# Second routing stage of a two-layer decoder: one power for two normalisations, rows made by ScalarE, expert weights prepared one stage earlier

**Trace summary.** How to read it: one execution, slowest core, us unless ns; L and a number is a source line. 1 busy time by engine, 2 the same in 40 slices (tenths; PEclk the granted TensorE clock), 3 DMA queues, 4 the chain that set the end, 5 groups by cost and what they waited for, 6 DMA issues and landing times. The chain is left out here.

```text
span 4462.3 us, 72667 instructions
## 1 busy us (share of the span) xinstructions
PE 3672.8 (82%) x22760; PEld 2244.3 (50%) x22761; DVE 3389.9 (76%) x5197; ACT 2640.9 (59%) x4951; POOL 1400.4 (31%) x1075
## 2 busy tenths in 40 slices
PE   1598998669786977999999999999999997593279
PEld 1133333348456973555555555555555554283268
DVE  5799999777443435898999999999898997676723
ACT  1666766435224756777777777777777774250045
POOL 1177777655471013110112121111221100153533
PEclk9899999865678986888898989888888888655589
DMA  1000000233212220000000000000000000421222
GB/s 47 0 1 0 0 0 0 90 86 124 66 64 62 67 76 12 6 10 7 10 10 11 6 11 10 9 7 10 11 10 6 10 3 10 167 57 43 87 83 68
DMA packets 172664, 151.60 MB, mean 34 GB/s; under 512 B 21834, under 2 KB 147547, under 8 KB 171876
## 3 DMA queue, kind: packets, MB, share of 16 engines
q1 hardware_dynamic: 158532, 117.77, 8.8%
q0 software_dynamic: 13824, 29.98, 2.2%
HBM read 88.47 MB, written 59.72 MB: 33 GB/s over the span
## 5 line engine op out<-in xcount | busy, mean ns | idle before, releaser
L2237 DVE COPY_PREDICATED at_tab<-at_bit,at_tab 128x1040 f32<-128x1040 int16 (+5 forms) x384 | 837.9, 2182 | 37.5 <-issue 0.5
L478 POOL TENSOR_TENSOR sc_drive<-sc_num,sc_wx 128x1024 f32<-128x1024 f32 x128 | 456.2, 3564 | 180.4 <-DVE sc_wx L497 111.4
L1906 PE MATMUL at_pa<-at_qz,at_kf 32*128 32x512 f32 x512 | 309.1, 955 | 9.7 <-ACT at_th L2058 4.0
L502 DVE TENSOR_TENSOR_SCAN sc_h<-sc_decay,sc_drive 128x1024 f32<-128x1024 f32 x128 | 292.0, 2281 | 5.6 <-POOL sc_drive L478 5.6
L2120 ACT ACTIVATE at_pr<-at_at,at_mx 128x128 f32<-128x128 f32 x1024 | 271.8, 417 | 31.4 <-DVEq L2227 24.5
L1832 POOL DMA_INDIRECT at_yt<-ys,at_from_row x136 | 268.6, 1975 | 60.5 <-issue 60.5
L2073 ACT ACTIVATE at_vint<-at_pa,at_cols 128x512 int32<-128x512 f32 x256 | 176.1, 688 | 178.1 <-PE at_pa L1915 177.6
L1846 POOL TENSOR_TENSOR at_xb<-at_x_in,at_bo 128x512 f32<-128x512 f32 x16 | 50.3, 3144 | 732.5 <-DVEq L2221 732.5
L1915 PEld LDWEIGHTS at_pa<-at_tri,at_th 128*128 128x128 f32 x2048 | 247.1, 194 | 48.2 <-issue 29.7
L1588 ACT ACTIVATE f_hid<-f_pf,f_ws 128x128 f32<-128x128 f32 x840 | 240.6, 369 | 45.9 <-PE f_pf L1541 45.7
L1944 PE MATMUL at_at<-at_over,all_ident 128*128 128x512 f32 x512 | 262.0, 593 | 2.7 <-DVEq L2255 2.6
(11 more groups left out here) (342 smaller groups left out, 8158.3 us busy)
## 6 DMA issues: line engine op xcount, KB each, us to landing
x<-m_x_in SPq DMA_DIRECT2D x48, 256.0 KB, 2.5
m_x_in<-x SPq DMA_DIRECT2D x48, 256.0 KB, 3.7
f_xr<-xs SPq DMA_DIRECT2D x76, 129.0 KB, 2.1
f_xr<-xs SPq DMA_DIRECT2D x140, 64.0 KB, 1.8
ys<-f_yo SPq DMA_DIRECT2D x136, 64.0 KB, 1.6
r_x_in<-x SPq DMA_DIRECT2D x32, 256.0 KB, 2.7
W_wt<-in_l0f_cat SPq DMA_DIRECT2D x1, 4624.0 KB, 16.9
W_wt<-in_l1f_cat SPq DMA_DIRECT2D x1, 4624.0 KB, 15.8
```

What stands on the lines that cost most here:

```text
L478: pool.tensor_tensor(drive[:, s], num[:, s], wx[:, s], ALU.mult).then_inc(drive_done, 1)
L502: dve.tensor_tensor_scan(h[:, :], decay[:, n % 2], drive[:, n % 2], 0.0, ALU.mult, ALU.add)
L1906: pe.matmul(pa[:, n % 2].rearrange("p (h q) -> p h q", h=HG), kf[own, c[2], tok_of(c)], qz[own, c[2], :, tok_of(c)], start=True, stop=True ...
L2237: dve.copy_predicated(tab[:, c, :, 0:n], bit[:, k % 2, :, 0:n], tab[:, c, :, 1 << k:W])
```

**Old kernel.**

- median of 3 runs: 4461.04 us (4460.84 to 4462.08)
- profiled execution: 4464.12 us, span 4462.3 us
- VectorE busy: 3389.9 us (76%)
- TensorE busy: 3672.8 us (82%)
- ScalarE busy: 2640.9 us (59%)
- GpSimd busy: 1400.4 us (31%)

**Task.**

```python
x = x + _L1_ffn_ref(_layernorm(x), ...)

def _L1_ffn_ref(input_features, centroids, ln_g, ln_b, w1, b1, w2, b2):
    x = input_features.reshape(-1, Df)
    aff = x @ centroids.T
    assign = jnp.argmax(aff, axis=1)
    order = jnp.argsort(assign)
    xs = x[order]
    es = assign[order]
    alpha = jax.nn.sigmoid(jnp.take_along_axis(aff[order], es[:, None], axis=1))
    y = jnp.zeros_like(xs)
    for e in range(nE):                                   # 8 experts
        h = _layernorm(xs, ln_g[e], ln_b[e])              # eps 1e-5
        h = jax.nn.relu(h @ w1[e].T + b1[e])
        ye = xs + h @ w2[e].T + b2[e]
        y = y + jnp.where((es == e)[:, None], ye, 0.0)
    out_sorted = alpha * y + (1.0 - alpha) * xs
    return out_sorted[inv]
```

**Change tried.** Three things change in the second layer; the first layer's routing keeps its arithmetic. The weights are prepared in `phase_mlstm`: the biases and gains are loaded beside the weights, TensorE forms the products of two experts in each of steps 10 to 13 of the first pass, and VectorE scales two experts in each of steps 14 to 17. In `phase_route` the second norm is no longer computed from the once normalised tokens: its spread is taken from the first variance v as v (1 + 1e-5) + 1e-10, and one GpSimd power on 8 columns gives both roots. And the twice normalised row is made by ScalarE straight from the input, as x times the second root plus a shift that VectorE forms.

```diff
 phase_mlstm
+            def expert_bias(e):
+                pe.wait_ge(s["ln_loaded"], 32)
+                pe.wait_ge(s["ahead_loaded"], 16 * len(ahead))
+                for f in range(FT):
+                    last = pe.matmul(bank_a[:, 0, e * FT + f:e * FT + f + 1], wt[:, e, f * P:(f + 1) * P], ln_b[:, e:e + 1],
+                                     start=True, stop=True)
+                last.then_inc(s["w_bias"], 1)
...
+                if experts and 10 <= k < 14:
+                    expert_bias(2 * k - 20)
+                    expert_bias(2 * k - 19)
...
+            def scale_expert(e):
+                if e == 0:
+                    dve.wait_ge(s["w_bias"], E)
+                    dve.tensor_tensor(wt[:, :, F:F + FT], wt[:, :, F:F + FT],
+                                      bank_a[:, 0, 0:E * FT].rearrange("p (e f) -> p e f", e=E), ALU.add)
+                dve.tensor_scalar(wt[:, e, 0:F], wt[:, e, 0:F], ln_g[:, e:e + 1], None, ALU.mult)
...
+                if experts and 14 <= k < 18:
+                    scale_expert(2 * k - 28)
+                    scale_expert(2 * k - 27)
 phase_route, load
+                    if not routed:
+                        sp.wait_ge(s["raised"], g - 2)
 phase_route, GpSimd
+                    if not routed:
+                        pool.wait_ge(s["raised"], 2 * b + 2)
...
-                    ln_rstd(pool, spread[:, g % 2], const["minus_half"], rstd[:, g % 2])\
+                    ln_rstd(pool, spread[:, g % 2], minus_half[:, :], rstd[:, g % 2])\
                         .then_inc(s["rstd_done"], 1)
-                if not routed and 0 <= i + 2 < G:
-                    g = i + 2
-                    pool.wait_ge(s["stats2_done"], g + 1)
-                    ln_rstd(pool, spread2[:, g % 2], const["minus_half"], rstd2[:, g % 2])\
-                        .then_inc(s["rstd2_done"], 1)
 phase_route, ScalarE
+            def raise_rows(g):
+                act.wait_ge(s["shifted"], g + 1)
+                for t in range(T):
+                    last = act.activation(row_of(g)[:, t, 0:D], x_in[:, g % 3, t, :], ACT.Identity,
+                                          scale=rstd[:, g % 2, T + t:T + t + 1], bias=shift[:, g % 2, t:t + 1])
+                last.then_inc(s["raised"], 1)
+
             for i in steps:
+                if not routed and 0 <= i + 2 < G:
+                    raise_rows(i + 2)
 phase_route, VectorE
-                dve.wait_ge(s["w_bias"], 1)
-                dve.tensor_tensor(wt[:, :, F:F + FT], wt[:, :, F:F + FT],
-                                  pk[:, 256:256 + E * FT].rearrange("p (e f) -> p e f", e=E), ALU.add)
-                for e in range(E):
-                    dve.tensor_scalar(wt[:, e, 0:F], wt[:, e, 0:F], ln_g[:, e:e + 1], None, ALU.mult)
...
+                if not routed and g >= 2:
+                    dve.wait_ge(s["raised"], g - 1)
+                ln_stats(dve, x_in[:, g % 3], stats[:, g % 2], mean_var[:, g % 2], const["eps5"], spread[:, g % 2, 0:T])
+                if not routed:
+                    dve.tensor_scalar(spread[:, g % 2, T:], mean_var[:, g % 2, :, 1], 1.0 + 1e-5, 1e-10, ALU.mult, ALU.add)
...
+                dve.scalar_tensor_tensor(shift[:, g % 2], mean_var[:, g % 2, :, 0], -1.0, rstd[:, g % 2, T:], ALU.mult, ALU.mult)
                 ln_apply(dve, xf[:, g % 2], x_in[:, g % 3], mean_var[:, g % 2], rstd[:, g % 2])
                 dve.drain().then_inc(s["normed"], 1)
-                ln_stats(dve, xf[:, g % 2], stats2[:, g % 2], mean_var2[:, g % 2], const["eps5"], spread2[:, g % 2])
+                dve.sem_inc(s["shifted"], 1)
                 dve.tensor_tensor(row_of(g)[:, :, D:2 * D], x_in[:, g % 3], xf[:, g % 2], ALU.add)
...
-            def normalise_again(g):
-                dve.wait_ge(s["rstd2_done"], g + 1)
-                ln_apply(dve, row_of(g)[:, :, 0:D], xf[:, g % 2], mean_var2[:, g % 2], rstd2[:, g % 2])
-                dve.drain()
```

More of the change, by code:

```diff
@@ L521, in _, with phase_mlstm @@
             chunks(dve, chunk)
-def phase_mlstm(nc, w, tag, x, ctx, out, const, eps, ahead, context, scan_out=None):
+def phase_mlstm(nc, w, tag, x, ctx, out, const, eps, ahead, context, scan_out=None, experts=None):
     SCALE = float(DH) ** -0.5
@@ L541, in phase_mlstm @@
         first = scan_out is not None
+        if experts:
+            wt, layer = experts
+            ln_g, ln_b = ph.sb("ln_g", [D, E]), ph.sb("ln_b", [D, E])
         c_in = ph.sb("c_in", [P, NC, T, D]) if first else None
@@ L580, in phase_mlstm @@
                     "q_turned", "c_turned", "c_copied", "q_kept", "c_kept", "gates_in", "forget_done", "log_done",
-                    "msum_done", "parts_done", "turned_back", "u_ready", "floor_done", "d_ready", "exp_done", "q_ready", "c_done", "pv_done", "h_read", "squared", "inputs_in", "c_stored",
+                    "msum_done", "parts_done", "turned_back", "u_ready", "floor_done", "d_ready", "exp_done", "q_ready", "c_done", "pv_done", "h_read", "squared", "inputs_in", "c_stored", "ln_loaded", "w_bias",
                     "sq_done", "hrstd_done", "summed")
@@ L650, in _ @@
                         sp.dma_start(to, frm).then_inc(s["ahead_loaded"], 16)
+                    if experts:
+                        sp.dma_start(ln_g[:, :], layer["ln_g"]).then_inc(s["ln_loaded"], 16)
+                        sp.dma_start(ln_b[:, :], layer["ln_b"]).then_inc(s["ln_loaded"], 16)
                 if g >= 1 and scan_out is not None:
@@ L1077, in phase_route @@
             cent = ph.sb("cent", [D, E])
-            ln_g = ph.sb("ln_g", [D, E])
-            ln_b = ph.sb("ln_b", [D, E])
             ids = ph.sb("ids", [P, S], I32)
@@ L1089, in phase_route @@
         stats, mean_var = ph.sb("stats", [P, 2, T, 6]), ph.sb("mean_var", [P, 2, T, 2])
[L1090 to L1093, removed]
+        NR = T if routed else 2 * T
+        rstd, spread = ph.sb("rstd", [P, 2, NR]), ph.sb("spread", [P, 2, NR])
+        minus_half, shift = ph.sb("minus_half", [P, NR]), ph.sb("shift", [P, 2, T])
         score = ph.sb("score", [P, T, E])
@@ L1119, in phase_route @@
         sent = [ph.sem(f"sent{k}") for k in range(4)]
-        s = ph.sems("w_loaded", "x_used", "stats_done", "rstd_done", "stats2_done", "rstd2_done", "normed", "turned", "kept",
+        s = ph.sems("w_loaded", "x_used", "stats_done", "rstd_done", "half_set", "shifted", "raised", "normed", "turned", "kept",
                     "r_ready", "r_kept", "scored", "score_read", "top_done", "exp_done", "hot_done", "ranked", "placed",
@@ L1129, in phase_route @@
         else:
-            loads += [(cent[:, :], w["cent"]), (ln_g[:, :], w["ln_g"]), (ln_b[:, :], w["ln_b"]), (ids[:, :], w["ids"]),
+            loads += [(cent[:, :], w["cent"]), (ids[:, :], w["ids"]),
                       (pad[:, RW - 1:RW].bitcast(I32), w["no_row"])]
@@ L1133, in phase_route, with row_of @@
         steps = range(-3, G + 2)
+        def row_of(g):
+            return rows[:, (g // 2) % 4, (g % 2) * T:(g % 2) * T + T, :]
         def batch_of(i):
@@ L1178, in send @@
                             in_=rows[:, b % 4, c, :], in_offset=None).then_inc(sent[b % 4], 16)
+            pool.wait_ge(s["half_set"], 1)
             for i in steps:
@@ L1198, in _ @@
             pe.wait_ge(s["w_loaded"], 16 * len(loads))
-            if not routed:
-                for e in range(E):
[L1202 to L1205, removed]
             def turn(g):
@@ L1289, in _ @@
         def _(dve):
+            dve.memset(minus_half[:, :], -0.5)
             dve.memset(carry[:, :, :], 0.0)
@@ L1294, in _ @@
             dve.drain().then_inc(s["pad_ready"], 1)
+            dve.sem_inc(s["half_set"], 1)
             dve.wait_ge(s["w_loaded"], 16 * len(loads))
-            if not routed:
-                dve.wait_ge(s["w_bias"], 1)
-                dve.tensor_tensor(wt[:, :, F:F + FT], wt[:, :, F:F + FT],
-                                  pk[:, 256:256 + E * FT].rearrange("p (e f) -> p e f", e=E), ALU.add)
-                for e in range(E):
-                    dve.tensor_scalar(wt[:, e, 0:F], wt[:, e, 0:F], ln_g[:, e:e + 1], None, ALU.mult)
-                dve.drain()
             def norm_stats(g):
                 dve.wait_ge(x_loaded[g % 3], 16 * (g // 3 + 1))
-                ln_stats(dve, x_in[:, g % 3], stats[:, g % 2], mean_var[:, g % 2], const["eps5"], spread[:, g % 2])
+                if not routed and g >= 2:
[3 more added lines that the diff above has]
+                    dve.tensor_scalar(spread[:, g % 2, T:], mean_var[:, g % 2, :, 1], 1.0 + 1e-5, 1e-10, ALU.mult, ALU.add)
                 dve.drain().then_inc(s["stats_done"], 1)
-            def row_of(g):
-                return rows[:, (g // 2) % 4, (g % 2) * T:(g % 2) * T + T, :]
             def row_free(g):
@@ L1329, in normalise @@
                 row_free(g)
+                dve.scalar_tensor_tensor(shift[:, g % 2], mean_var[:, g % 2, :, 0], -1.0, rstd[:, g % 2, T:], ALU.mult, ALU.mult)
```

(13 more changed lines are left out.)

**Estimate beforehand.** VectorE was taken to set the second routing's pace after its opening, with GpSimd's sends ending it. The sum 18 + 44 - 5 = 57 us turned 4461 into 4404 us, between 4391 and 4416.

**Effect.** Run time went down by 0.9%.

The kernel takes 4422.97 us (4419.84 to 4427.95) where the kernel before took 4461.56 (4460.84 to 4462.26) in the same comparison: 38.6 us less, ratio 0.991, interval 0.9898 to 0.9923. The profiled execution took 4419.84 us, with a span of 4418.1. It is faster, as predicted, but by two thirds of the forecast's 57 us, and 7 us above the upper end of its range (4391 to 4416).

A forecast was written before the change was run, and what follows sets the result against it.

The forecast's parts named there:

- The opening: Start of the second routing: without the wait for bias products and the weight scaling, statistics start sooner, giving 18 us.
- The rows: Second routing from first statistics to last send: less VectorE work per group, 185.8 us falling to 141, 44 us less.
- The power: GpSimd in the second routing: one power on eight columns should take near 1.65 us, less than two old ones.
- two of the routing's groups: Second routing: a pair of groups should fall from 21.6 us to about 15.2, just above GpSimd's own 13.5.
- VectorE's waits for freed rows: Second routing: these waits, some 5 us, should shrink because GpSimd starts each group's sends after one power, not two.
- the tail: End of the second routing: GpSimd's 28 sends after its last power, about 1.27 us each, keep their length, moving forward.
- The price in the gated memory: First pass of the gated memory: 3.4 us of scaling and a few TensorE products cost perhaps 5 us back together.
- The clock rising too late for the expert tiles: Tile stage: TensorE running on at half clock would lose more than the gain, about 4500 us; slower given 0.02.

**Why the direction was right and the size was not.**

**The main cause.** The forecast was 57 us less, and 38.6 came out, because two instructions that the change leaves in the first routing make the attention, two stages later, longer: 15.6 us in the two profiles (2141.6 to 2157.2). The instructions are VectorE's fill of the tile that holds the power's exponent, `dve.memset(minus_half[:, :], -0.5)`, and its raise, `dve.sem_inc(s["half_set"], 1)`. The excerpt of the diff doesn't show them, and they run in both routings, though only the second needs them. With the two (and GpSimd's wait for the raise) left out of the first routing the change gave 57.8 us (ratio 0.9861, 0.9846 to 0.9876). The kernel before with only a fill and a raise added on VectorE in its first routing took 10.6 us more (ratio 1.0023, 1.0014 to 1.0032, which is 6 to 14 us). Leaving them out puts their price at 19 us (57.8 less 38.6), but across two comparisons, in the second of which the unchanged kernel's executions spread by 14 us. So their price lies somewhere from 10.6 to 19 us, of a shortfall of 18. The second routing itself gave 58.7 us of the 62 (18 and 44) forecast for it. By its terms as measured the change was worth some 55 us, so that 57.8 comes so near to 57 is partly luck.

**How two instructions reach a later stage.** The fill takes 0.06 us, and both lie some 500 us ahead of the attention. With them, VectorE stands for about 0.45 us ahead of its predicated copies 14 times in the attention, 6.4 us together; without them it stands 8 times, 3.9 us, mostly at another place. In the timeline of the kernel before, the gap is ahead of the step after the copy:

```profile
2449.28 2.56 DVE L2237 COPY_PREDICATED at_tab<-at_bit,at_tab 128x2032 f32<-128x2032 int16 x1
2452.33 2.29 DVE L2249 TENSOR_TENSOR at_step<-at_tab 128x2048 f32<-128x2048 f32 x1 [0.48 <-issue]
```

In the kernel after it is ahead of the copy:

```profile
2445.86 2.57 DVE L2257 COPY_PREDICATED at_tab<-at_bit,at_tab 128x2032 f32<-128x2032 int16 x1 [0.44 <-issue]
2448.54 2.29 DVE L2269 TENSOR_TENSOR at_step<-at_tab 128x2048 f32<-128x2048 f32 x1
```

The profile shows nothing that VectorE waited for, and the instructions and their lengths are the same. By exclusion, what the two instructions change is where the loop stands in VectorE's program: delaying the attention by fills on GpSimd left the gaps where they were, and the kernel before with the two added has no new tile. But no run added one of the two alone, or moved the loop by other means, and what VectorE does in that time no run here shows. The Trainium skill ("Perfetto Trace Analysis", section "The 4-stage abstract model") puts fetching in a decode stage ahead of the work. That would fit, but it isn't shown.

**Why 2.5 us of gaps go with 10 us and more.** The attention's loop makes 7 passes, each over a pair of groups; a pass is read here from one store of the attention to the next but one. Here are a pass of the kernel after, and two passes of the change without the two instructions in the first routing (window, its us, busy us and count of PE, PEld, DVE, ACT and POOL, granted clock, DMA share, GB/s):

```profile
2441.41:2700.84 259.43, 247.91 (x1329) 137.70 (x1328) 236.55 (x205) 193.48 (x335) 46.79 (x29) 0.86 0.03 9
```

```profile
2448.18:2704.39 256.21, 244.11 (x1329) 136.18 (x1328) 236.37 (x205) 193.18 (x334) 46.76 (x29) 0.87 0.03 9
...
3217.46:3478.62 261.16, 249.98 (x1328) 139.03 (x1328) 236.49 (x205) 193.03 (x333) 42.06 (x29) 0.85 0.03 9
```

VectorE's busy time is the same, and TensorE's grows as its granted clock falls, for the same products. Six passes can be read so in each of the eight traces. In the four kernels with the two instructions every pass has two gaps and takes 257.6 to 261.1 us, 259.3 in the mean. In the four without them every pass has one gap; 15 of their 24 passes are shorter than any with two, but others take 258 to 261 us, and the mean is 257.7. That is 1.6 us a pass, some 11 us in 7 passes, which fits the price above. So long passes at a lower clock come without the second gap as well, only less often: in one execution of the kernel before with its attention delayed, most passes were long and the attention took 2155.1 us. That the gap brings the lower clock about isn't shown; no run held the clock fixed. How the two instructions cost 10 us and more stays open; that they do is shown.

**The opening, forecast 18 us:** 18.4, measured by moving the preparation alone (routing 221.4 to 203.0 us). The statistics start 5.1 us behind the stage's start, as the forecast read: they wait for the small loads only.

**The rows, forecast 44 us:** 40.5 us of the routing, measured by changing the rows alone, and 40.1 in the kernel after (185.8 to 145.7 us from the first statistics to the last send). The power held: on 8 columns it took 1.657 us where 1.65 was expected, and two of the routing's groups took 15.2 to 15.7 us where 15.2 were. VectorE's waits for freed rows shrank only from 5.5 to 3.0 us, and 3.1 us of waiting for ScalarE's rows are new. The term was some 4 us too high, and the part of it that failed is the tail. The forecast said that GpSimd's sends behind its last power keep their length, 28 sends in 35.5 us. With one power for each group instead of two, the last one comes a step earlier in the loop, so 32 sends stand behind it, one of them after 2.1 us of waiting for VectorE: 42.4 us, at the same 1.27 us a send. The stretch ahead of the tail took 103.3 us, 2 less than the 105.5 that the forecast left for it.

**The price in the gated memory, forecast 5 us:** 5.2 in the kernel after, 3.1 with the preparation alone.

**The clock rising too late for the expert tiles, the forecast's way to slower:** it didn't happen; the tiles took 196.2 us, 1.6 less than before.

**The step that failed** is one that the forecast never wrote down: its sum (18 for the opening, 44 for the rows, less 5 for the preparation) puts the first routing and the attention at nothing, as if stages with unchanged work kept their time. The three last stages gave 55 us (58.7 and 1.6 less, 5.2 more), and the attention took back 15.6. The first routing keeps its arithmetic, but a diff that touches a function called twice touches both calls; the forecast costed the second and took the first for unchanged.

**What to carry to other kernels.**

When a function serves several stages, guard set-up that only one of them needs: here two unneeded instructions in the first use cost 10 to 19 us. Add up a change over all the stages of both traces, unchanged ones too, before trusting that the time went where the diff is. A range for such a change has to hold what its longest stage may do with unchanged code, here 15.6 us in 2150, and not only the errors of the terms. And one profiled execution of a long stage is not its typical time: the same attention code took 2141.6 us in one trace and 2155.1 in another, only 3.7 us of fills apart.

**What was unexpected of the hardware.**

- Two more VectorE instructions ahead of a long stage moved its gaps from 7 ahead of a step and 1 ahead of a copy (3.9 us) to 14 ahead of copies (6.4 us), in all four kernels that had them, whatever else was changed.
- One more gap of about 0.45 us in each pass went with 1.6 us more per pass in the mean (257.7 to 259.3). Passes of 258 to 261 us, at a granted clock of 0.85 to 0.87, occur without it too.
- Fills on GpSimd of 3.7 and 5.7 us ahead of the attention, which leave VectorE's program as it is, moved the ratios by next to nothing (1.0003 where the kernel before is 1, and 0.9913 where the change is 0.991).
- A GpSimd power costs 1.01 to 1.04 us on 4 columns, 1.66 on 8 and 2.91 on 16, so one on 8 is cheaper than two on 4 by 0.4 us.
